# Running times of a selective scan: the time steps as stationary operand, the triangle of ones as moving operand

**Trace summary.** How to read it: one execution, slowest core, us unless ns; L and a number is a source line. 1 busy time by engine, 2 the same in 40 slices (tenths; PEclk the granted TensorE clock), 3 DMA queues, 4 the chain that set the end, 5 groups by cost and what they waited for, 6 DMA issues and landing times.

```text
span 962.1 us, 15548 instructions
## 1 busy us (share of the span) xinstructions
PE 881.6 (92%) x4568; PEld 684.7 (71%) x4568; DVE 738.8 (77%) x2010; ACT 515.9 (54%) x1011; POOL 483.9 (50%) x552
## 2 busy tenths in 40 slices
PE   5999999899588788777999999999999999999997
PEld 4888888787355455545777777778777877777776
DVE  5769888564588888876878788787878877878875
ACT  4788777765799999885332333333233323323320
POOL 2165578885678787878363424244144442341100
PEclk8999999999688988979999999999999999999999
DMA  6235775466445544543530402304114132040000
GB/s 179 104 119 179 203 204 183 140 132 166 126 118 163 175 143 149 176 118 121 202 100 23 175 30 77 133 22 157 40 44 153 38 131 71 22 174 22 22 20 25
DMA packets 63689, 110.07 MB, mean 114 GB/s; under 512 B 18538, under 2 KB 44436, under 8 KB 60564
## 3 DMA queue, kind: packets, MB, share of 16 engines
q1 hardware_dynamic: 54388, 90.23, 29.6%
q0 software_dynamic: 7168, 18.03, 6.6%
q10 hardware_dynamic: 2080, 1.19, 0.8%
HBM read 61.51 MB, written 47.92 MB: 114 GB/s over the span
## 4 chain that ended last, share of the span: by engine, by line
PE 61%; DVE 13%; POOL 9%; DMA 6%; ACT 5%; issue 5%; SPq 1%; another core or an unknown queue 0%; DVEq 0%; POOLq 0%; ACTq 0%
PE bank L1531 33%; POOL sm L750 6%; PE bank L1211 6%; PE bank L1473 5%; PE bank L1446 3%; PE bank L1495 2%; DVE ssm L2023 2%; PE bank L1332 2%; PE bank L1391 2%; DMA score_scratch<-score 1%; PE bank L1383 1%; PE bank L1222 1%; PE bank L1485 1%; ACT dtri L1020 1%; PE bank L1520 1%
## 5 line engine op out<-in xcount | busy, mean ns | idle before, releaser
L813 POOL DMA_INDIRECT xtm<-y_scratch,idxu x112 | 116.2, 1037 | 75.7 <-DVE idxu L2015 44.8
L1531 PE MATMUL bank<-wexph,xhl 128*128 128x512 f32 x512 | 143.3, 401 | 1.3 <-DVE xhl L2068 1.3
L1531 PE MATMUL bank<-wexph,cr 128*128 128x512 f32 x512 | 142.4, 400 | 0.0
L825 POOL TENSOR_TENSOR ssm<-ssm,rg 128x512 f32<-128x512 f32 x30 | 35.2, 1195 | 149.1 <-DVE ssm L2023 149.1
L1531 PEld LDWEIGHTS bank<-wexph,xhl 128*128 128x128 f32 x512 | 93.3, 188 | 22.7 <-issue 2.1
L1531 PEld LDWEIGHTS bank<-wexph,cr 128*128 128x128 f32 x512 | 93.5, 188 | 20.2
L750 POOL TENSOR_TENSOR sm<-sm,rg 128x512 f32<-128x512 f32 x80 | 102.7, 1284 | 6.1
L1012 ACT ACTIVATE rg<-dists,aown 128x512 f32<-128x512 f32 x128 | 82.0, 723 | 5.7 <-POOL sm L750 5.7
L1947 DVE TENSOR_TENSOR rg<-rg,bank 128x512 f32<-128x512 f32 x112 | 72.3, 680 | 15.6 <-PE bank L1332 13.8
L1531 PE MATMUL bank<-wexpl,xhl 128*128 128x512 f32 x256 | 80.7, 396 | 0.0
L1531 PE MATMUL bank<-wexpl,cr 128*128 128x512 f32 x256 | 80.4, 395 | 0.0
(11 more groups left out here) (329 smaller groups left out, 2077.7 us busy)
## 6 DMA issues: line engine op xcount, KB each, us to landing
xin<-in_x SPq DMA_DIRECT2D x16, 1024.0 KB, 6.9
res_gate_scratch<-rg SPq DMA_DIRECT2D x16, 1024.0 KB
rg<-res_gate_scratch SPq DMA_DIRECT2D x8, 2048.0 KB
y_scratch<-ysb SPq DMA_DIRECT2D x16, 512.0 KB, 2.9
out<-stage SPq DMA_DIRECT2D x16, 512.0 KB, 2.7
rows_scratch<-stage SPq DMA_DIRECT2D x8, 580.0 KB
bc_scratch<-r SPq DMA_DIRECT2D x16, 288.0 KB
rows_scratch<-xr SPq DMA_DIRECT2D x6, 580.0 KB
```

What stands on the lines that cost most here:

```text
L813: pool.indirect_dma_start(out=xtm[:, t, h * P:(h + 1) * P], out_offset=None, in_=y_d[b // GB].rearrange("q p s c -> (q p s) c"), in_offset ...
L825: pool.tensor_tensor(z[:, k, :], z[:, k, :], rg[:, k, cols], ALU.add).then_inc(z_ready.sem, 1)
L1531: last = pe.matmul(bank[4 + i][:, :], x_[:, k, i * P:(i + 1) * P], w[:, 2 * ep * KC + k:2 * ep * KC + k + KC + 1:KC, :], start=(n + k == 0 ...
```

**Old kernel.**

| | before |
|---|---|
| median time | 954.95 us |
| span of the profiled execution | 962.1 us |
| TensorE (PE) busy | 881.6 us (92%) |
| weight loads (PEld) busy | 684.7 us (71%) |
| VectorE (DVE) busy | 738.8 us (77%) |
| ScalarE (ACT) busy | 515.9 us (54%) |
| GpSimd (POOL) busy | 483.9 us (50%) |

**Reference program.**

```python
dt = jax.nn.softplus(dbc[:, :, 0])
...
def step(h, inp):
    dA_t, dB_t, x_t, C_t = inp
    h = dA_t[:, :, None, :] * h + dB_t[:, :, None, :] * x_t[..., None]
    y_t = jnp.einsum('bhds,bhs->bhd', h, C_t)
    return (h, y_t)
# dA = exp(dt * A), for 8 states s, 2 heads, 8 images of 1024 tokens
```

**Patch.** The running times are now formed by 16 small matmuls per chunk, one for each tile t and each head's half h. The stationary operand is the column of time steps of the tile, broadcast over 64 columns; the moving operand is the 64-column half of the triangle matrix `cumu`. The matmul with the large numbers comes first. ScalarE's eight scaled copies per chunk, GpSimd's two such products for the first two chunks, the tiles `dtri` and `same`, and their signal go.

```diff
-        same = sb("same", [P, P])
...
-        dtri = sb("dtri", [P, ST, SUB])
...
-        dtri_ready = signal("dtri_ready", 1)
...
-            pool.memset(same[:, :], 0.0).then_inc(pool_setup, 1)
...
-            pool.memset(same[0:SUB, 0:SUB], 1.0).then_inc(pool_setup, 1)
-            pool.wait_ge(pool_setup, 19)
-            pool.memset(same[SUB:P, SUB:P], 1.0).then_inc(pool_setup, 1)
...
-                pool.tensor_tensor(dtri[:, :, :], bc(dt_of(c), 2, SUB), bc(tri[:, :], 1, ST), ALU.mult).then_inc(
-                    dtri_ready.sem, 1)
...
-            up_to_token(Chunk(0))
...
-            up_to_token(Chunk(1))
...
-            def up_to_token(c):
-
-                act.wait_ge(xr_ready[c.row].sem, xr_ready[c.row].at(c.turn4, 32))
-                act.wait_ge(b_full.sem, b_full.at(c.q, 0))
-                for t in range(ST):
-                    last = act.activation(dtri[:, t, :], tri[:, :], ACT.Copy, scale=dt_of(c)[:, t:t + 1])
-                last.then_inc(dtri_ready.sem, 1)
...
-                up_to_token(Chunk(q + 2))
...
             def times_of(c):
 
-                pe.wait_ge(dtri_ready.sem, dtri_ready.at(c.q, 1))
+                pe.wait_ge(xr_ready[c.row].sem, xr_ready[c.row].at(c.turn4, 32))
                 pe.wait_ge(dist_set.sem, dist_set.at(c.q, 0))
-                pe.matmul(bank[B_BANK][:, :], same[:, :], dtri[:, :, :].rearrange("p s n -> p (s n)"),
-                          start=True, stop=False)
                 pe.matmul(bank[B_BANK][:, :], identr[:, :], bigr[:, :, :].rearrange("p s n -> p (s n)"),
-                          start=False, stop=True).then_inc(b_full.sem, 1)
+                          start=True, stop=False, skip_group_check=True)
+                for t in range(ST):
+                    for h in range(HEADS):
+                        last = pe.matmul(bank[B_BANK][h * SUB:(h + 1) * SUB, t * SUB:(t + 1) * SUB],
+                                         bc(dt_of(c)[:, t], 1, SUB), cumu[:, h * SUB:(h + 1) * SUB],
+                                         start=False, stop=(t == ST - 1), skip_group_check=True)
+                last.then_inc(b_full.sem, 1)
```

More of the change, by code:

```diff
@@ L579, in _ @@
             deviations(0)
-            pool.wait_ge(pool_setup, 15)
+            pool.wait_ge(pool_setup, 14)
             pool.affine_select(out=cumu[:, :], in_=cumu[:, :], compare_op=ALU.is_ge, fill=0.0, base=0,
@@ L585, in _ @@
                                    pattern=[[-1, P]], channel_multiplier=1).then_inc(pool_setup, 1)
-            pool.wait_ge(pool_setup, 18)
-            pool.memset(same[0:SUB, 0:SUB], 1.0).then_inc(pool_setup, 1)
-            pool.wait_ge(pool_setup, 19)
-            pool.memset(same[SUB:P, SUB:P], 1.0).then_inc(pool_setup, 1)
-            pool.wait_ge(pool_setup, 20)
+            pool.wait_ge(pool_setup, 17)
             pool.affine_select(out=cumu[:, SUB:P], in_=cumu[:, SUB:P], compare_op=ALU.is_ge, fill=0.0,
@@ L717, in gather_rows @@
                         xr_ready[c.row].sem, 16)
-            def up_to_token(c):
-                pool.wait_ge(xr_ready[c.row].sem, xr_ready[c.row].at(c.turn4, 32))
-                pool.wait_ge(b_full.sem, b_full.at(c.q, 0))
-                pool.tensor_tensor(dtri[:, :, :], bc(dt_of(c), 2, SUB), bc(tri[:, :], 1, ST), ALU.mult).then_inc(
-                    dtri_ready.sem, 1)
             for b in range(NB - 1):
@@ L1644, in constants @@
                                           ALU.subtract))
-                dve.wait_ge(pool_setup, 22)
+                dve.wait_ge(pool_setup, 19)
                 dve.wait_ge(act_setup, 2)
```

**Estimate beforehand.** The prediction saw no single engine limiting the scan, its chain of waits passing through ScalarE's copies in some chunks and GpSimd's sums in others. 6.5 us gained minus 3 us given back made 3.5 us faster: 951.5 us, range 943 to 960 us.

**Outcome.** The kernel needs nearly the same time, 0.3% less.

The changed kernel takes 953.33 us (median of 20 runs) against 955.9 us for the kernel before (20 runs). The ratio of the times is 0.997, with a 95% interval of 0.9957 to 0.9982: about 2.9 us faster, between 1.7 and 4.1 us.

The account below looks back on a forecast made before the run.

Parts of the forecast that it names:

- most of ScalarE's saving is slack: Scan, later chunks: GpSimd's additions of 1.28 us each follow one another, so what ScalarE saves there gains nothing.
- Term 1, the copies: Scan: removing ScalarE's eight scaled copies per chunk gains 1.0 to 1.2 us in some six chunks, 6 to 7 us.
- Term 2, the passes: TensorE, running times: 32 short passes at 0.07 us take 2.2 us, 1.2 us more per chunk than the two long ones.
- The charge of 3 us: Scan: TensorE's new passes, partly absorbed by its wait for the kernel matrix, give back 0.5 us in each of six chunks.
- The strongest way to the slower side: TensorE passes cost 0.13 us each, 3.2 us more; distances late in nearly every chunk; near 963 us; slower chance 0.26.

**Why the prediction was right or wrong.**

The forecast was 951.5 us, 3.5 us faster, as the difference of two terms: ScalarE's copies worth 6.5 us, and 3 us given back by TensorE. Measured is a ratio of 0.997, about 2.9 us faster. The direction and the sum held, and so did the idea that most of ScalarE's saving is slack.

**The main cause of the outcome.** The change frees 23.3 us of ScalarE, and with the copies taken out alone the kernel ends only 4.3 us earlier (950.28 against 954.5 us). GpSimd stands close behind ScalarE. In four chunks it runs without waiting for anyone for 12.93 us, before and after alike (51.66 and 51.71 us for the four). With two of GpSimd's six additions a chunk cut from 512 columns to 16, these four chunks took 49.49 us with the copies and 45.02 us with the change, so there the copies did count (one trace each, and the gap between these two executions was larger than that of the medians). In five of the eight chunks ahead of them, with the copies gone, a loop through its additions takes 11.0 us, where the trace of the kernel before had 12.05 us a chunk on average. TensorE's new form then gives part of the 4.3 us back: 3.3 us where it was put in alone with the copies kept (956.93 us), 1.4 us by the difference between the copies gone (0.9955) and the whole change (0.997). The second figure is within the intervals' error of both nothing and the first.

**Term 1, the copies.** They were put at 6 to 7 us, in about six chunks, with 1.0 to 1.2 us in each. Taken out alone they were worth 4.3 us (2.8 to 5.9), taken out from under the new matmuls about 6.1 us (by estimate 4.3 to 7.9). So 6.5 us is too high by the first and fits the second, and the two do not differ beyond their error. The spread over the chunks was not as forecast: between the trace of the kernel before and the one without copies lie (96.40 - 91.91) / 8 = 0.56 us a chunk over eight chunks, and by estimate the gain is capped near 12.05 - 11.0 = 1.05 us by GpSimd's loop, which the prediction saw only for the later chunks. The trace of before is of an untypically long execution, so both figures are rather too high.

**Term 2, the passes.** This step failed in size. The forecast took 0.07 us for a pass of 64 columns, so 2.2 us for 32 and 1.2 us more than before. Measured are 0.036 us and 1.15 us, which is 0.13 us more than the two long ones (1.02 us); from the first to the last matmul of the step it is 1.55 against 1.25 us, 0.3 us more. The estimate lay between a row with 128 stationary columns (0.13 us) and one with 32 (0.04 us) and should have gone to the latter. Why a pass is this cheap is not shown. Both of those rows have 128 moving columns, the new passes 64. And in both cheap forms the matmuls move on to another column group of the array, here after every matmul, in the row with 32 columns after every second one. The Trainium skill, page "TensorEngine Tiling (Array Packing)", section "Key Properties", says that different tiles can load weights and multiply in parallel; 0.036 us a pass is consistent with it, and no run here changed the order of the halves to show it.

**The charge of 3 us.** It came out near the 3.3 us measured with the copies kept, though from a wrong sum: 0.5 us in six chunks was forecast, 0.3 us in up to 15 chunks would make 4.5 us at most. Measured in the other order, with the copies taken out first, both terms were too high, the copies by 2.2 us (6.5 against 4.3) and the charge by 1.6 us (3 against 1.4), and the two errors nearly cancel in the sum. That the total came so close was partly luck.

**What the prediction left out.** It took TensorE's time as additive. It is not: with the passes issued twice, by estimate some 14 us more work (0.93 us a chunk at the full clock), the kernel was 5.3 us slower than the changed one, and with none of them 7.4 us slower. The granted clock in the scan was 0.94 with the passes twice, 0.91 in the changed kernel and 0.77 with none. What part of the change's own 2.9 us is due to the clock stays open. Over all runs the median clock of the whole kernel was 0.967 and 0.968 in two sets of runs of the kernel before and 0.972 in the changed one. With the two levels of 1.2 and 2.4 GHz that is, by estimate, some 62 and 53 us spent at the lower one, and 9 us less of it could save up to half of that, some 4.5 us of TensorE's time, more than the whole gain. But the kernel with the copies gone had a median clock of only 0.9695 and is the fastest of those with full sums.

**The strongest way to the slower side** in the prediction was a pass at 0.13 us, with an end near 963 us. No row after comes near that price at either clock: at 1.2 GHz the 32 passes took 1.98 us, 0.06 us each.

**What to carry to other kernels.**

Before work is taken off an engine that shows on the chain, look for the closed loop that would be next and time it: here loops of 11.0 and 12.9 us a chunk through GpSimd left at most about one of ScalarE's two microseconds in the earlier chunks and none in four later ones. Taking TensorE work out of a stage in which its clock already wavers can cost more than the work: here some 1.1 us a chunk less made the kernel 7.4 us slower. So judge such a change together with the granted clock of the stage. Cut into 32 short passes that alternate between the two halves of the array's columns, the same product took TensorE 0.13 us more a chunk (1.15 against 1.02 us), and the whole step 0.3 us more.

**What the runs showed of the hardware.**

- TensorE's speed in a mixed stage depended on how much it had to do. The same kernel with zero, one and two sets of 32 short passes a chunk had clocks of 0.77, 0.91 and 0.94 in the scan and ratios of 1.0047, 0.997 and 1.0026 to the kernel before (960.63, 953.33 and 957.93 us): the middle is the fastest.
- Eight records of one line took 0.89 us on the chain at 2.4 GHz and 1.71 us at 1.2 GHz. The 32 short passes took 1.15 and 1.98 us.
- A float32 pass with 64 stationary columns, all of them the same column of data read again, and 64 moving columns took 0.036 us. No run here had the same passes without the broadcast, so whether the broadcast costs anything is not shown.
